# Normalising x in two whole-tile steps on Pool and VectorE in a graph-network layer

## The diff under test

`x_cent` = x - mean is made by Pool for a whole 128x512 tile, with the mean broadcast along each row; DVE then multiplies the whole tile by the broadcast reciprocal deviation. ACT's two rows and the negative mean on DVE are gone. Loads of x move from Pool's queue to SyncE's, the first two ahead of the weights. In the diff, `there` and the waits work as before.

```diff
-        neg_mean = sb("neg_mean", [P, PAIR, ACT_ROWS])
+        x_cent = sb("x_cent", [P, PAIR, ROWS, P])
 SyncE:
+            load_first_x(0)
+            load_first_x(1)
             (weights)
+            for g in range(2, X_BUFS):
+                load_first_x(g)
+            def load_x(t):
+                wait_count(sp, s_cent, t.g - t.depth(X_BUFS) + 1)
+                wait_count(sp, s_keep, t.g - t.depth(X_BUFS) + 1)
+                row = LAST_BASE // ROWS if is_last(t) else t.g * P
+                sp.dma_start(x_in[:, t.ring(X_BUFS), :], x_rows[bass.ds(row, P), :]) \
+                    .then_inc(s_x[t.ring(X_BUFS)], 16)
                 def turn(at):
                     load_edges(at(LOAD_E_AHEAD))
+                    load_x(at(LOAD_X_AHEAD))
 Pool:
-            for g in range(X_BUFS):
-                pool.dma_start(x_in[:, g, :], x_rows[g * P:(g + 1) * P, :]).then_inc(s_x[g], 16)
+            def centre_x(t):
+                pool.wait_ge(s_var, t.g + 1)
+                wait_count(pool, s_hat, t.g - t.depth(PAIR) + 1)
+                pool.tensor_tensor(x_cent[:, t.ring(PAIR), :, :],
+                                   x_in[:, t.ring(X_BUFS), :].rearrange("p (r f) -> p r f", r=ROWS),
+                                   mean_var[:, t.ring(PAIR), :, 0:1].to_broadcast([P, ROWS, P]), ALU.subtract) \
+                    .then_inc(s_cent, 1)
                 def turn(at):
-                    wait_for_slot(at(LOAD_X_AHEAD))
+                    centre_x(at(2))
                     keep_x(at(3))
-                    load_x(at(LOAD_X_AHEAD))
 ScalarE:
                     std_x(at(3))
-                    normalise_rows(at(2))
                     relu_h2(at(0))
 VectorE:
             def x_stats(t):
+                wait_count(dve, s_cent, t.g - t.depth(PAIR) + 1)
-            def negative_mean(t):
...
             def normalise(t):
+                dve.wait_ge(s_rstd1, t.g + 1)
+                dve.wait_ge(s_cent, t.g + 1)
                 wait_count(dve, s_xps, t.g - t.depth(PAIR) + 1)
-                for r in range(ACT_ROWS, ROWS):
-                    last = dve.tensor_scalar(x_hat[:, t.ring(PAIR), r, :], x_rows_of(t)[:, r, :],
-                                             mean_var[:, t.ring(PAIR), r, 0:1], rstd1[:, t.ring(PAIR), r:r + 1],
-                                             ALU.subtract, ALU.mult)
-                last.then_inc(s_hat, 1)
+                dve.tensor_tensor(x_hat[:, t.ring(PAIR), :, :], x_cent[:, t.ring(PAIR), :, :],
+                                  rstd1[:, t.ring(PAIR), :].unsqueeze(2).to_broadcast([P, ROWS, P]), ALU.mult) \
+                    .then_inc(s_hat, 1)
 TensorE, turn_x:
                 pe.wait_ge(s_hat, t.g + 1)
-                pe.wait_ge(s_hat_act, t.g + 1)
```

More of the change, by code:

```diff
@@ L34 @@
 UNROLL = 4
-ACT_ROWS = 2
 X_BUFS = 4
@@ L238, in gnn_layer @@
         s_aggps = sem("agg_ps_ready")
-        s_hat_act = sem("x_hat_rows_ready")
-        s_nmean = sem("neg_mean_ready")
+        s_cent = sem("x_centred")
         s_xhi = sem("x_hi_ready")
@@ L342, in _, with load_first_x @@
                 sp.dma_start(next_i[0:DST_PARTS - 1, :], dst_runs[1:DST_PARTS, 0:1]).then_inc(s_next, 16)
+            def load_first_x(g):
+                sp.dma_start(x_in[:, g, :], x_rows[g * P:(g + 1) * P, :]).then_inc(s_x[g], 16)
+            load_first_x(0)
+            load_first_x(1)
             for tile, src in ((w1[:, 0, :], w1_dram[0:P, :]), (w1[:, 1, :], w1_dram[P:2 * P, :]),
@@ L369, in load_edges @@
                 load_windows(t)
+            def load_x(t):
+                if not there(t) or is_preloaded(t):
+                    return
+                wait_count(sp, s_cent, t.g - t.depth(X_BUFS) + 1)
[3 more added lines that the diff above has]
+                    .then_inc(s_x[t.ring(X_BUFS)], 16)
             sp.wait_ge(s_ix, IX_STARTS[0])
@@ L389, in turn @@
                 def turn(t):
+                    load_x(t)
                     with sp.Fori(0, GEN_BATCHES // GEN_EDGE_BUFS) as k:
@@ L440, in _ @@
             pool.wait_ge(s_weights, 16 * WEIGHT_LOADS)
-            def wait_for_slot(t):
-                if not there(t) or is_preloaded(t):
+            def centre_x(t):
+                if not there(t):
                     return
[L446 to L456, removed]
+                pool.wait_ge(s_var, t.g + 1)
[4 more added lines that the diff above has]
+                    .then_inc(s_cent, 1)
             def keep_x(t):
@@ L490, in turn @@
                 def turn(t):
-                    load_x(t)
                     keep_x(t)
+                    centre_x(t)
                     add_and_store(t)
@@ L522, in std_x @@
                                bias=eps_col[:, :]).then_inc(s_std1, 1)
[L524 to L534, removed]
             def relu_x(t):
@@ L611, in turn @@
                 def turn(t):
-                    for stage in (std_x, normalise_rows, relu_x, copy_agg, relu_h1, relu_h2, place_b3, sum_squares, std_y):
+                    for stage in (std_x, relu_x, copy_agg, relu_h1, relu_h2, place_b3, sum_squares, std_y):
                         stage(t)
@@ L773, in reciprocal_x, with normalise @@
                 dve.wait_ge(s_std1, t.g + 1)
-                wait_count(dve, s_hat_act, t.g - t.depth(PAIR) + 1)
                 dve.reciprocal(rstd1[:, t.ring(PAIR), :], std1[:, t.ring(PAIR), :]).then_inc(s_rstd1, 1)
-            def negative_mean(t):
+            def normalise(t):
                 if not there(t):
@@ L781, in negative_mean @@
                 dve.wait_ge(s_rstd1, t.g + 1)
[L782 to L788, removed]
-                wait_count(dve, s_xps, t.g - t.depth(PAIR) + 1)
-                for r in range(ACT_ROWS, ROWS):
-                    last = dve.tensor_scalar(x_hat[:, t.ring(PAIR), r, :], x_rows_of(t)[:, r, :],
-                                             mean_var[:, t.ring(PAIR), r, 0:1], rstd1[:, t.ring(PAIR), r:r + 1],
-                                             ALU.subtract, ALU.mult)
-                last.then_inc(s_hat, 1)
+                dve.wait_ge(s_cent, t.g + 1)
+                wait_count(dve, s_xps, t.g - t.depth(PAIR) + 1)
+                dve.tensor_tensor(x_hat[:, t.ring(PAIR), :, :], x_cent[:, t.ring(PAIR), :, :],
+                                  rstd1[:, t.ring(PAIR), :].unsqueeze(2).to_broadcast([P, ROWS, P]), ALU.mult) \
+                    .then_inc(s_hat, 1)
             def low_x(t):
@@ L847, in turn @@
                     reciprocal_y(at(-2))
-                    negative_mean(at(2))
                     scale_y(at(-2))
@@ L873, in turn @@
                     reciprocal_x(t)
-                    negative_mean(t)
                     normalise(t)
```

## What the kernel has to compute

```python
def _layernorm(x, axis=-1, eps=1e-05):
    m = jnp.mean(x, axis=axis, keepdims=True)
    v = jnp.var(x, axis=axis, keepdims=True)
    return (x - m) / jnp.sqrt(v + eps)

h = jnp.maximum(_layernorm(x), 0.0)                       # x: 50000 x 128
agg = segment_sum(edge_attr_128, dst, num_segments=50000) # 50000 edges, sorted by dst
h = jnp.concatenate([h, agg], axis=-1)
h = relu(h @ W1 + b1)
h = relu(h @ W2 + b2)
h = h @ W3 + b3
out = x + (h - mean(h)) * rsqrt(var(h) + 1e-5) * ln_gamma + ln_beta
```

## The kernel as it stood

| what | value |
|---|---|
| time, median of three (lowest, highest) | 551.66 us (551.11, 551.75) |
| profiled execution: its own time, its span | 550.34 us, 548.7 us |
| busy share of the span: PE, DVE, ACT, POOL | 94%, 94%, 91%, 66% |
| mean granted TensorE clock | 0.989 |
| chain that ended last: PE, DVE, issue, ACT, POOL | 87%, 7%, 2%, 1%, 1% |
| hardware queue (edges): packets' time, share of 16 engines | 25.4% |
| software queue (x loads, stores): packets' time, share of 16 engines | 28.5% |

### Profiler output for the unedited kernel

How to read it: one execution, slowest core, us unless ns; L and a number is a source line. 1 busy time by engine, 2 the same in 40 slices (tenths; PEclk the granted TensorE clock), 3 DMA queues, 4 the chain that set the end, 5 groups by cost and what they waited for, 6 DMA issues and landing times.

```text
span 548.7 us, 16029 instructions
## 1 busy us (share of the span) xinstructions
PE 515.1 (94%) x3184; PEld 419.0 (76%) x3185; DVE 515.3 (94%) x2013; ACT 500.5 (91%) x1675; POOL 361.7 (66%) x408
## 2 busy tenths in 40 slices
PE   3699999999999999999999999999999999999980
PEld 2578878788788788788887777878888788788870
DVE  6889999999999999999999999999999999999952
ACT  2289999999999999999999999999999999999981
POOL 5657666667667667666676666766676677677631
PEclk9999999999999999999999999999999999999995
DMA  4356566565565555555655555555565565565311
GB/s 125 109 164 198 181 189 184 169 184 178 170 178 178 174 177 173 181 179 163 191 181 160 181 163 176 171 178 178 165 188 180 161 190 178 163 185 182 118 41 54
DMA packets 102105, 91.07 MB, mean 166 GB/s; under 512 B 13160, under 2 KB 89445, under 8 KB 102084
## 3 DMA queue, kind: packets, MB, share of 16 engines
q0 software_dynamic: 15760, 51.43, 28.5%
q1 hardware_dynamic: 86324, 39.41, 25.4%
HBM read 65.19 MB, written 25.60 MB: 165 GB/s over the span
## 4 chain that ended last, share of the span: by engine, by line
PE 87%; DVE 7%; issue 2%; ACT 1%; POOL 1%; DVEq 0%; ACTq 0%; POOLq 0%
PE agg_ps L998 22%; PE h_ps L1021 15%; PE y_ps L1031 14%; PE h_ps L1011 11%; PE h_ps L1012 8%; PE h_ps L1013 8%; PE x_ps L984 8%; DVE result L835 1%; DVE stats L758 1%; DVE x_hat L791 1%; DVE one_hot L816 1%; ACT squares L581 0%; DVE agg_lo L809 0%; PE agg_ps L911 0%; DVE mean_var L767 0%
## 5 line engine op out<-in xcount | busy, mean ns | idle before, releaser
L300 POOL TENSOR_TENSOR result<-result,x_keep 128x512 f32<-128x512 f32 x97 | 122.7, 1265 | 90.3 <-DVE result L835 90.3
L998 PE MATMUL agg_ps<-one_hot,edges 128*128 128x88 f32 (+1 forms) x1176 | 144.7, 273 | 0.1
L998 PEld LDWEIGHTS agg_ps<-one_hot,edges 128*128 128x128 f32 x1176 | 140.3, 193 | 0.4 <-issue 0.4
L1031 PEld LDWEIGHTS y_ps<-w3c,h 128*128 128x128 f32 x784 | 102.8, 191 | 48.2 <-issue 45.9
L464 POOL TENSOR_TENSOR x_keep<-x_in,beta_all 128x512 f32 (+1 forms) x98 | 127.0, 1297 | 15.4 <-issue 8.6
L835 DVE SCALAR_TENSOR_TENSOR result<-y_ps,rstd,gamma_all 128x128 f32<-128x128 f32 x392 | 109.3, 338 | 0.2
L1031 PE MATMUL y_ps<-w3c,h 128*128 128x128 f32 x784 | 103.4, 275 | 1.4 <-ACT y_ps L573 1.4
L1021 PE MATMUL h_ps<-h,w2s 128*128 128x512 f32 x196 | 104.2, 613 | 0.1
L581 ACT ACTIVATE squares<-y_ps 128x128 f32<-128x128 f32 x392 | 102.3, 280 | 0.0
L305 POOL DMA_DIRECT2D out_dram<-result x97 | 54.6, 563 | 61.3 <-POOL result L300 61.3
L530 ACT ACTIVATE x_hat<-x_in,neg_mean,rstd 128x128 f32<-128x128 f32 x196 | 85.2, 484 | 0.0
(11 more groups left out here) (108 smaller groups left out, 757.1 us busy)
## 6 DMA issues: line engine op xcount, KB each, us to landing
edges<-in_edge_attr_dram SPq DMA_DIRECT2D x588, 64.0 KB, 1.9
x_in<-in_x_dram POOLq DMA_DIRECT2D x98, 256.0 KB, 2.9
out_dram<-result POOLq DMA_DIRECT2D x97, 256.0 KB, 2.5
dst_i<-in_dst_dram SPq DMA_DIRECT2D x1, 195.3 KB
out_dram<-result SPq DMA_DIRECT2D x1, 168.0 KB
w<-in_L_gnn_W_dram SPq DMA_DIRECT2D x2, 64.0 KB, 2.4
dst_win<-in_dst_dram,row_i POOLq DMA_INDIRECT x5, 2.6
w2s<-in_L_gnn_W_dram SPq DMA_DIRECT2D x1, 64.0 KB, 2.6
```

Source lines behind the costliest of these rows:

```text
L300: eng.tensor_tensor(r, r, kept(t), ALU.add).then_inc(s_out, 1)
L998: last = pe.matmul(sums[:, :, q:q + n], edges[:, t.ring(EDGE_BUFS), w, :], hots[:, w, :, 0:n], start=True, stop=True)
L1031: last = pe.matmul(y[:, r * P:(r + 1) * P], h2[:, t.ring(PAIR), r * P:(r + 1) * P], w3c[:, :], start=False, stop=(r == ROWS - 1), skip_gro ...
```

## Timing with the edit

Run time went up by 5.1%.

The changed kernel took 579.81 us (579.12 to 579.97) against 551.70 us: a ratio of 1.0509, 95% interval 1.0496 to 1.0522, 28.1 us slower.

A forecast was written before the change was run, and what follows sets the result against it. Pool was taken to become the fullest engine at 5.2 us a turn, with DVE's collisions making 5.3 us. 551.7 + 10 (collisions) + 2 (startup) = 564 us, range 541 to 592.

The forecast's parts named there:

- the price of the collision: Loop turns: DVE's multiply and one-hot wait for Pool's passes, 0.1 us a turn, 97 x 0.1 = 10 us.
- the load issue that Pool saved: Pool's turn: the 0.56 us issue of the x load is gone, already left out of the 5.2 us sum.
- Pool becomes the fullest engine, 5.2 us a turn.: Loop: with a third whole-tile pass, centring about 1.28 us, Pool fills 5.2 us a turn without waiting for DVE.
- DVE falls to about 5.0 us, ScalarE well below the floor.: Loop: ScalarE loses two activations a turn, DVE the negative mean; DVE about 5.0 us, ScalarE well below TensorE's 4.96 us.
- priced as a draw: DVE's turn: one whole-tile multiply costs the same as the two row multiplies it replaces.
- the floor of 4.96 us: Loop: TensorE's 32 matmuls need at least 4.96 us a turn, read from the early turns of the profile before.
- The forecast's other side: Loop: DVE's steps fall into Pool's 1.35 us without a tile pass; turn 5.05 us, time 540 us; faster 0.22.
- The start: 2 us.: Startup: Pool centres the first group only after its five window loads, issued for 4.93 us, have landed; 2 us added.

## Looking back

### Why the prediction was right in direction and short in size

The forecast was 564 us, range 541 to 592, slower; the kernel took 579.8 us. The direction held, and the kind of collision (DVE waiting for Pool's passes) was the right one; its place and its size were not, and the loss is 28.1 us in place of 12. That the loop's turn came out near the forecast (5.23 us for 5.3) is luck: it was forecast from a full Pool, and Pool was not full.

**The main cause.** DVE's one-hot, which the change does not touch, reads two SBUF tiles and waited for two passes of Pool over tiles, centring and keeping, in the straight-line turns (those written out ahead of and behind the loop): 3.25 to 3.32 us in place of 0.70 us seven times, and three more were lengthened less, 20.9 us in all. With one wait more, which holds the centring back until the one-hot of the group before is made, and with all work kept, the kernel took 559.5 us: 20.3 of the 28.1 us came back.

**The step that failed: the price of the collision.** The prediction saw that two-input DVE steps wait for Pool's passes, named the multiply and the one-hot as exposed, and then put 0.1 us on every one of 97 turns, 10 us. The loop measured otherwise: 5.23 us a turn against 5.22, 0.4 us over its 84 turns. The loss is not spread: in the loop the one-hot is through before the centring begins and loses nothing, and in seven straight-line turns it waited for two whole passes, about 2.6 us each. A mean over all turns could not show it, and the trace of before had no long one-hot. In the loop Pool's store follows its add by 0.66 us, in the straight-line turns by 0.30 us; but this does not decide by itself, for one straight-line one-hot, with the centring 0.40 us behind its start, took 0.69 us. A likely reason, argued and not shown, is a wait that moved: in the kernel before, Pool's wait for a free x buffer held its next pass until DVE had finished `x_hat` in the same turn, and the change took that wait to SyncE with the loads. The prediction counted only the load issue that Pool saved.

**"Pool becomes the fullest engine, 5.2 us a turn."** Wrong. The centring took 1.06 us, not 1.28, and Pool still waited for DVE before its add, 73.2 us in all. From the kernel with the added wait (559.5 us), making Pool's keep small (1.05 us a turn less work) changed the time by only 1.8 us, to 557.8 us.

**"DVE falls to about 5.0 us, ScalarE well below the floor."** ScalarE did: 451.5 us busy in place of 500.5. DVE did not: the whole-tile multiply, priced as a draw, takes 0.97 us in the loop where the two row multiplies had taken 0.77 (59.6 us over 77 turns), and 0.68 us when Pool's add is done on 8 of 128 columns only. So the wait for the add, 0.29 us, eats most of what the negative mean (0.40 us a turn before) gave back. With the added wait and the small add a turn took 4.95 us and the kernel 537.6 us: the floor of 4.96 us read from the profile before was right. The forecast's other side, a turn of 5.05 us and 540 us, fails on this wait.

**The start: 2 us.** The cause was right in part, the size small. The first one-hot came 5.7 us later: DVE's first multiply started 4.64 us later, 2.6 us of it for Pool's wait for its window loads and 2.0 us for the two passes of Pool ahead of it, and took 1.06 us longer because it met the next pass. Moving Pool's wait behind its turns gave 1.4 us alone, where the first multiply then took 3.88 us, and 2.8 us once the one-hots were short. The forecast left out that this multiply collides too.

**The loads on SyncE's queue** were taken as harmless. Alone they gave 551.15 us, 0.6 us less than the kernel before. Of the 28.7 us that the span grew, 1.8 us lie behind the last one-hot, and as much shows there with the loads alone (25.9 against 24.1 us); no term of the forecast stood for it, and its cause stays open.

### What to carry to other kernels

A step given to Pool is paid for on DVE: list the DVE instructions that read two SBUF tiles and see which pass of Pool each can meet, in the straight-line turns as well as in the loop, because the same one-hot took 0.70 us in the one and up to 3.32 us in the other. Where two such streams must cross, fix their order with a wait, even one that the data do not need: here it gave back 20 us. When a transfer is moved, see which waits move with it. And look at the greatest duration of an instruction beside its median: 3318 ns against 696 ns found the cause, while busy shares hid it.

### What the runs showed of the hardware

- A DVE instruction can begin in the records 0.42 us ahead of a Pool pass and still run behind it and the next one (one-hot 56.39 to 59.66 us, passes 56.81 to 59.08 us), although at the same place inside the store's issue it runs in 0.70 us when the pass is held by a semaphore. It also ran in 0.69 us in group 7 of the changed kernel, begun 0.40 us ahead of the loop's first pass, and in 0.70 us in the kernel before, begun 0.48 us ahead of the keep. That a pass waiting in Pool's queue takes the ports before its record begins fits all of these, but was only argued.
- Two Pool passes back to back do not always let DVE in between: the multiply of the first group got in at 25.7 us between a keep and a centring, which then took 1.49 us in place of 1.05; the one-hots of groups 4 to 6 did not, and with Pool's wait for its windows moved the first multiply was held through three passes (22.00 to 25.88 us).
- A DVE step that reads one tile and a scalar of each partition can wait too: a `dst_rel` of the changed kernel, begun at 27.65 us under Pool's keep, took 1.29 us, where the others took 0.27 to 0.29 us.
- In the changed kernel the same Pool sequence has a gap of 0.66 us between its add and its store inside the loop and of 0.30 us in straight-line code.
- Pool's pass over 128x512 with a mean broadcast along each row took 1.06 us, against 1.27 to 1.29 us with two full-width inputs or a broadcast row.
